# One block for attention and layers, unbounded cell writes, stores on ScalarE, and 2304 dense nodes

## The edit

Attention and layers run in one block: their semaphores are made at the start and cleared at the end, and layers waits for attention's last stores and cell writes by semaphore. GpSimd's drains at the blocks' ends are left out. The cell writes have no bounds check any more: a repeated edge, which was written out of bounds, gets a cell of its own behind the matrix. In the layers the stores and the loads of x1 are issued on ScalarE's queue, so that SyncE only streams. The third pass has 512 columns in place of 384: 2304 dense nodes, 293 columns of cells in place of 277, 16 tiles fewer to gather in each layer, 63 chunks in place of 65, and 18 node blocks in place of 17 that are dense. Dense steps before a node's product stop at a pass's edge. `DENSE_LAST` stays 56 and `LATE_CELLS` 84. The core of the diff, changes of indentation left out:

```diff
-PASS_COLS = [512, 512, 384, 384, 384]
+PASS_COLS = [512, 512, 512, 384, 384]
...
-ZEROS = 476
+ZEROS = 504
...
-    with stack:
+    with nc.Block(no_gpsimd_drain=True) as block:
...
+            nc.gpsimd.iota(m.spare[:], [[P, OWN]], base=BLOCKS * P * DENSE, channel_multiplier=1,
+                           allow_small_or_imprecise_dtypes=True)
...
-    cells = m.adj.rearrange("n d -> (n d)")[:, None]
+    cells = m.adj_all.rearrange("n d -> (n d)")[:, None]
     for j in columns:
-        pool.indirect_dma_start(cells, bass.IndirectOffsetOnAxis(ap=m.cell[:, j:j + 1], axis=0), m.times[:, j:j + 1], None,
-                                bounds_check=BLOCKS * P * DENSE - 1, oob_is_err=False).then_inc(s["built"], 16)
+        pool.indirect_dma_start(cells, bass.IndirectOffsetOnAxis(ap=m.cell[:, j:j + 1], axis=0), m.times[:, j:j + 1], None).then_inc(s["built"], 16)
...
-    nc.vector.tensor_copy(m.cell[:], m.later).then_inc(counted, 1)
+    nc.vector.tensor_tensor(m.cell[:], m.later, m.spare[:], ALU.min).then_inc(counted, 1)
...
+def layers(nc, m, a, block, s, stored):
...
         for w in sweeps:
             table_done(pool, w.l)
+            if not w.l:
+                pool.wait_ge(stored["put"], 16 * BLOCKS)
...
-            def x1_in(w, i):
-
-                if not w.final or not w.there(i):
-                    return
-                if i >= 2:
-                    sp.wait_ge(s["out"].sem, s["out"].done(i - 2))
-                else:
-                    sp.wait_ge(s["htrans"].sem, s["htrans"].done(w.slot0 - 1))
-                sp.dma_start(final_x[i % 2], block_rows(m.x1, w.block(i))).then_inc(s[f"kept{i % 2}"], 16)
-
-            def second(w, i):
-                if w.final:
-                    if w.there(i - 1):
-                        sp.wait_ge(s["out"].sem, s["out"].done(i - 1))
-                        sp.dma_start(block_rows(a["out"], w.block(i - 1)), m.l_msg[:, (i - 1) % 2, :]).then_inc(s[f"saved{(i - 1) % 2}"], 16)
-                    x1_in(w, i + 1)
-                elif w.there(i - 2):
-                    u = w.slot0 + i - 2
-                    sp.wait_ge(s["relu"].sem, s["relu"].done(u))
-                    sp.dma_start(block_rows(m.tables[w.l + 1], w.block(i - 2)), m.l_msg[:, u % 2, :]).then_inc(s[f"put{u % 2}"], 16)
-
+        sp.wait_ge(stored["put"], 16 * BLOCKS)
         sp.dma_start(m.dst_at, m.at_dram).then_inc(s["places"], 16)
+        sp.wait_ge(stored["built"], 16 * OWN)
         bunch(0)
         for w in sweeps:
             sent = 0
             table_done(sp, w.l)
-                while sent < STREAM:
-                    stream(w, sent)
-                    sent += 1
-                x1_in(w, 0)
-
-                def chunk(q):
-                    nonlocal sent
-                    i = w.slot_at(q)
-                    while sent < min(STEPS, steps_done(q - 1) + STREAM):
+            while sent < STEPS:
                     stream(w, sent)
                     sent += 1
-                    if i is not None:
-                        second(w, i)
-
-                w.walk(chunk, lambda i: None, lambda i: second(w, i))
-            for parity in range(2):
-                sp.wait_ge(s[f"saved{parity}"], 16 * ((BLOCKS + 1 - parity) // 2))
...
-                            dense((done + steps_done(q) + 1) // 2)
+                        edge = -(-done // BLOCKS) * BLOCKS
+                        some = (done + steps_done(q) + 1) // 2
+                        dense(min(some, edge) if done < edge else some)
...
+        def message_out(w, i):
+
+            if not w.final and w.there(i - 2):
+                u = w.slot0 + i - 2
+                act.wait_ge(s["relu"].sem, s["relu"].done(u))
+                act.dma_start(block_rows(m.tables[w.l + 1], w.block(i - 2)), m.l_msg[:, u % 2, :]).then_inc(s[f"put{u % 2}"], 16)
+
+        def x1_in(w, i):
+
+            if not w.final or not w.there(i):
+                return
+            if i >= 2:
+                act.wait_ge(s["out"].sem, s["out"].done(i - 2))
+            else:
+                act.wait_ge(s["htrans"].sem, s["htrans"].done(w.slot0 - 1))
+            act.dma_start(final_x[i % 2], block_rows(m.x1, w.block(i))).then_inc(s[f"kept{i % 2}"], 16)
+
+        def rows_out(w, i):
+
+            if w.final and w.there(i - 1):
+                act.wait_ge(s["out"].sem, s["out"].done(i - 1))
+                act.dma_start(block_rows(a["out"], w.block(i - 1)), m.l_msg[:, (i - 1) % 2, :]).then_inc(s[f"saved{(i - 1) % 2}"], 16)
+
         def second(w, i):
+            rows_out(w, i)
+            x1_in(w, i + 1)
+            message_out(w, i)
...
-            pool.wait_ge(s["built"], 16 * OWN)
...
-        prepare(nc, m, a)
+        attended, layered = signals(nc, "attend", ATTENDED), signals(nc, "layers", LAYERED)
+        prepared = signals(nc, "prepare", PREPARED)
+        prepare(nc, m, a, prepared, (attended, layered))
+        nc.clear_and_free_semaphores(handles_of(prepared))
         irregular = nc.values_load(m.irregular[0:1, 0:1], min_val=0, max_val=3 * CHUNKS * CHUNK + P * 3 * CHUNKS)
         with nc.If(irregular < 1):
-            attention(nc, m, a)
-            layers(nc, m, a)
+            with nc.Block(no_gpsimd_drain=True) as block:
+                attention(nc, m, a, block, attended)
+                layers(nc, m, a, block, layered, attended)
...
+        nc.clear_and_free_semaphores(handles_of(attended) + handles_of(layered))
+        nc.all_engine_barrier()
```

More of the change, by code:

```diff
@@ L136, in free, with signals, handles_of, credit @@
         return n + 1
+def signals(nc, name, sems):
+    made = {}
+    for key, buffers in sems.items():
+        sem = nc.alloc_semaphore(f"{name}_{key}")
+        made[key] = sem if buffers is None else Count(sem, buffers)
+    return made
+def handles_of(made):
+    return [c.sem if isinstance(c, Count) else c for c in made.values()]
+def credit(pool, made):
+    for c in made.values():
+        if isinstance(c, Count) and c.buffers:
+            pool.sem_inc(c.sem, c.buffers)
 def phase(nc, name, **sems):
@@ L239, in _ @@
                            allow_small_or_imprecise_dtypes=True).then_inc(s["iota"].sem, 1)
-            pool.wait_ge(s["pairs"], 16)
+            pool.wait_ge(s["fact_put"], 16)
             load_list(m.pair_first, m.pair_dram[None, :].to_broadcast([P, PAIRS]))
+            for made in later:
+                credit(pool, made)
             for t in range(TILES):
@@ new lines, in _ @@
+    def _(pool):
+        for w in sweeps:
+            table_done(pool, w.l)
+            if not w.l:
+                pool.wait_ge(stored["put"], 16 * BLOCKS)
+            for v in range(w.chunk0 * DEPTH, (w.chunk0 + WORK) * DEPTH):
+                k = v % QUADS
+                if v >= QUADS:
+                    pool.wait_ge(s["summed"].sem, s["summed"].done((v - QUADS) // DEPTH))
+                for j, t in enumerate(quad_tiles(v)):
+                    pool.indirect_dma_start(m.quad_ring[:, k, j, :], None, m.tables[w.l],
+                                            bass.IndirectOffsetOnAxis(ap=m.src[:, t:t + 1], axis=0)).then_inc(s[f"rows{k}"], 16)
@@ new lines, in _, with sweep_step, flip, turn @@
+    @block.tensor
+    def _(pe):
+        def sweep_step(w, d):
+            u = w.step0 + d
+            k, j, cols = u % STREAM, d % BLOCKS, PASS_COLS[d // BLOCKS]
+            pe.wait_ge(s[f"pair{u // 2 % HELD_PAIRS}"], pair_landed(u // 2))
+            pe.wait_ge(s["cast"].sem, s["cast"].done(u))
+            if j == 0:
+                pe.wait_ge(s["turned"].sem, s["turned"].free(w.pass0 + d // BLOCKS))
+            for half in range(2):
+                last = nc.tensor.matmul(m.ps[:, 2 + half, 0:cols], m.m_rows[:, u % HELD_ROWS, half * P:(half + 1) * P], m.a_rows[:, k, 0:cols],
+                                        start=(j == 0), stop=(j == BLOCKS - 1))
+            last.then_inc(s["streamed"].sem, 1)
+        def flip(w, q):
+            u, rows = w.chunk0 + q, lanes_of(q) * LANE
+            pe.wait_ge(s["kept"].sem, s["kept"].done(u))
+            pe.wait_ge(s["placed"].sem, s["placed"].done(u))
+            pe.wait_ge(s["merged"].sem, s["merged"].free(u))
+            for k in range(2):
+                last = nc.tensor.matmul(m.ps[:, 1, k * VIEW:(k + 1) * VIEW], m.kept_sums[0:rows, u % 2, k * P:(k + 1) * P],
+                                        m.lane_put[0:rows, u % 2, :], start=True, stop=True)
+            last.then_inc(s["flipped"].sem, 1)
+        def turn(w, i):
+            if w.final or not w.there(i):
+                return
+            u = w.slot0 + i
+            pe.wait_ge(s["h"].sem, s["h"].done(u))
+            pe.wait_ge(s["ht"].sem, s["ht"].free(u))
+            transpose_block(nc, m, 4, m.b_h).then_inc(s["htrans"].sem, 1)
+        def combine(w, i, q=None):
+            if not w.there(i):
+                return
+            n = w.block(i)
+            if w.dense(i):
+                pe.wait_ge(s["turned"].sem, s["turned"].done(w.pass0 + part_of(n * P)))
```

(275 more changed lines are left out.)

1105 lines of the change are left out of this document (400 added, 705 removed).

## What the kernel has to compute

```python
h = relu(layernorm(x))
f = h @ W_n                                  # [6250, 256], 8 heads of 32
e = leaky_relu((left(f)[src] + right(f)[dst] + edge_terms) / 3)
a = exp(e - segment_max(e, dst)[dst])
x1 = x + segment_sum(f[src] * a, dst) / segment_sum(a, dst)
h = relu(layernorm(x1))
for l in range(3):
    msg = relu(h @ pW[l] + pb[l])
    mean = segment_sum(msg[src], dst) / max(degree, 1)
    o = mean @ lW[l] + lb[l] + h @ rW[l]
    h = o / norm(o)                          # silu after the first two layers
out = x1 + layernorm(h) * ln_w + ln_b
```

## The kernel as it stood

| | |
|---|---|
| time of the profiled execution / its span | 4144.99 us / 4143.4 us |
| PE, DVE, ACT, POOL busy | 3203.7, 1548.5, 1358.7, 2525.6 us |
| attention's first gather | starts at 102.27 us, 8.23 us after the barrier wait began |
| attention, 600 to 800 us | PE busy 148.56 of 200 us, POOL 128.09 |
| 1600 to 1700 us, the last cell writes | PE busy 9.86 of 100 us, POOL 70.11, DMA share 0.02 |
| end of attention | last message activation at 1761.69 us, first gather of layers at 1767.11 us |
| layer 0, 2200 to 2400 us | PE busy 185.09 of 200 us, POOL 125.78, granted clock 0.95 |
| end of layer 2, 4000 to 4143 us | PE busy 79.83 of 143 us, granted clock 0.71 |

### One profiled run, no edit

How to read it: one execution, slowest core, us unless ns; L and a number is a source line. 1 busy time by engine, 2 the same in 40 slices (tenths; PEclk the granted TensorE clock), 3 DMA queues, 4 the chain that set the end, 5 groups by cost and what they waited for, 6 DMA issues and landing times. The chain is left out here.

```text
span 4143.4 us, 45123 instructions
## 1 busy us (share of the span) xinstructions
PE 3203.7 (77%) x12845; PEld 1883.7 (45%) x12845; DVE 1548.5 (37%) x5381; ACT 1358.7 (33%) x3235; POOL 2525.6 (61%) x2654
## 2 busy tenths in 40 slices
PE   7488777787768773468999987798999768887884
PEld 5366655565556552223444543243544323344442
DVE  5287544444445441302322223122322222433344
ACT  4355444444444441212333332132333212222220
POOL 2566666666666667266666664666666646666663
PEclk9577777777777775679999998799999888999996
DMA  7586555555555551145555553455555435556662
GB/s 208 168 263 195 155 141 157 145 147 147 145 145 151 150 150 43 32 151 148 167 166 161 173 159 104 140 156 153 176 160 174 133 113 162 170 170 183 181 181 71
DMA packets 491900, 631.28 MB, mean 152 GB/s; under 512 B 163477, under 2 KB 402096, under 8 KB 491648
## 3 DMA queue, kind: packets, MB, share of 16 engines
q0 software_dynamic: 122192, 324.68, 28.5%
q1 hardware_dynamic: 369072, 303.63, 23.9%
q10 hardware_dynamic: 384, 0.00, 0.0%
HBM read 558.00 MB, written 70.05 MB: 152 GB/s over the span
## 5 line engine op out<-in xcount | busy, mean ns | idle before, releaser
L1192 POOL DMA_INDIRECT ring<-message_table,src_index x1545 | 1467.8, 950 | 932.3 <-issue 423.7
L1276 PE MATMUL ps<-ring,attention_work 128*128 128x384 f32 (+1 forms) x2940 | 1237.8, 565 | 194.3 <-issue 140.1
L577 POOL DMA_INDIRECT ring<-attention_table,src_index x784 | 757.9, 967 | 480.9 <-issue 244.3
L1276 PEld LDWEIGHTS ps<-ring,attention_work 128*128 128x128 f32 x2940 | 574.9, 201 | 727.7 <-issue 520.5
L1794 PE MATMUL ps<-ring,one_hot 128*128 128x265 f32 x1568 | 618.1, 506 | 162.2 <-issue 160.1
L1794 PEld LDWEIGHTS ps<-ring,one_hot 128*128 128x128 f32 x1568 | 344.8, 243 | 244.0 <-issue 212.4
L1561 ACT ACTIVATE ring<-one_hot 128x384 f32<-128x384 uint8 (+1 forms) x735 | 359.6, 553 | 218.2 <-remote 133.2
L1423 DVE TENSOR_TENSOR attention_work<-attention_work,ps 128x160 f32<-128x160 f32 (+2 forms) x225 | 63.6, 295 | 828.5 <-DMA root<-in_x 649.4
L1755 PEld LDWEIGHTS ps<-attention_work 128*128 128x128 f32 x1568 | 316.6, 246 | 113.7 <-issue 42.8
L586 POOL DMA_INDIRECT dense_adjacency<-times,cell x277 | 274.8, 992 | 84.4 <-issue 84.4
L1346 PE MATMUL ps<-ring,attention_work 128*32 128x256 f32 x3090 | 288.1, 409 | 29.4 <-issue 27.1
(11 more groups left out here) (184 smaller groups left out, 3275.4 us busy)
## 6 DMA issues: line engine op xcount, KB each, us to landing
attention_work<-message_table SPq DMA_DIRECT2D x360, 256.0 KB
attention_work<-in_dst_edges SPq DMA_DIRECT2D x112, 448.0 KB
ring<-message_table,src_index POOLq DMA_INDIRECT x1545
one_hot<-dense_adjacency SPq DMA_DIRECT2D x63, 336.0 KB
one_hot<-dense_adjacency SPq DMA_DIRECT2D x42, 448.0 KB
attention_sums<-sums_out SPq DMA_DIRECT2D x112, 132.5 KB
dense_adjacency<-root SPq DMA_DIRECT2D x14, 952.0 KB
ring<-attention_table,src_index POOLq DMA_INDIRECT x784
```

The source lines that it names most:

```text
L577: pool.indirect_dma_start(m.ring[:, k, t, 0:cols], None, table, bass.IndirectOffsetOnAxis(ap=m.src[:, at:at + 1], axis=0)).then_inc(s[f"ro ...
L1192: pool.indirect_dma_start(m.quad_ring[:, k, j, :], None, m.tables[w.l], bass.IndirectOffsetOnAxis(ap=m.src[:, t:t + 1], axis=0)).then_inc( ...
L1276: last = nc.tensor.matmul(m.ps[:, 2 + half, 0:cols], m.m_rows[:, u % HELD_ROWS, half * P:(half + 1) * P], m.a_rows[:, k, 0:cols], start=(j ...
```

## On the chip

Run time went down by 1.0%.

The changed kernel took 4103.18 us (median of 7 runs, 4091.93 to 4108.04) against 4143.97 us of the kernel before in the same job: ratio 0.9897, 95% interval 0.9883 to 0.9910, so 1.0% or about 43 us less by the ratio (the medians lie 41 us apart). Run again in a later job, where the kernel before took 4174.99 us, it took 4153.78 us, ratio 0.9949 (0.9932 to 0.9965), about 21 us less. The direction is the same, the size differs from job to job. The profiled execution of the changed kernel was one of the longer ones, 4117.06 us with a span of 4115.2 us, so its trace shows 28.2 us of difference.

What follows compares the result with a forecast made beforehand. It took attention as bound by GpSimd's indirect DMAs, the layers' chunks 0 to 55 by TensorE, their ends by the node chain. Sum: 21 - 10 + 67 + 16 - 53 - 8 - 2 = +31 us, so 4176 us, range 4128 to 4203.

Steps and rivals of the forecast that it cites:

- the layers are bound by TensorE: In the layers, chunks 0 to 55: TensorE sets the pace, so added dense columns and node blocks cost their time.
- 16 more cell writes: In attention, or its tail of late writes: each write lies on the path with its whole 1.3 us, +21 us.
- no bounds check: In attention: without the check a write may come down to a gather's 1.25 us; 293 writes give back some 10 us.
- wider dense matmuls: In the layers: 128 columns more cost 0.11 us in each of 588 dense matmuls, +67 us.
- two more node blocks in the dense stretch: In each layer: two more blocks, about 3.4 us each in the first two layers, 1 us in the last, +16 us.
- two chunks fewer behind the last dense step: At each layer's end, bound by the node chain: two chunks of 8.8 us leave each layer, 53 us less.
- drains and barriers: Their removal gives about 4 us before attention and 4 us between attention and layers, 8 us less.
- stores off SyncE: In the layers: stores on ScalarE move off SyncE's loads, for which TensorE hardly waits in the steady part, 2 us less.
- the gathers saved there count only within this: At each layer's end: the saved gathers got no term beside the 53 us of two chunks fewer.
- The sentence on the other side: Dense columns fill TensorE's idle time, at most half of 67 us shows, fewer passes start late: 4125 us; chance of faster 0.25.

## Looking back

### Why the prediction was wrong

It forecast 4176 us, 31 us more; the kernel became 43 us faster in one comparison (ratio 0.9897) and 21 us in a second, later one (0.9949).

**The main cause.** In the layers the pace is set by GpSimd, which issues the gathers, and the wider third pass of dense matmuls takes 48 of them away. With 16 gathers a layer added to the kernel before, and TensorE's work untouched, it took 69 us more (ratio 1.0165, 1.0135 to 1.0194). With 128 columns added to the third pass's matmuls and the gathers untouched, 49.6 us more of TensorE's busy time cost 10 us (1.0025, 1.0011 to 1.0038). With the wider pass alone the kernel was 21 us faster (0.9949, 0.9932 to 0.9966). That one edit trades TensorE work which is nearly hidden for GpSimd work which is not.

In the traces 35 of the 47 us that the layers lost lie behind the last dense matmuls, where two chunks of gathers fewer are left, and 12 before them.

**The step that failed: "the layers are bound by TensorE".** The prediction gives no row for it; the nearest in the table ahead of it is a busy share of 92%, 185 of 200 us, in a layer that is followed by a projection. The last layer has no projection. Up to its last dense matmul TensorE has 571 us of work, against 625 in layer 0, and this stretch takes 698.1 us against 706.2. Had TensorE been the limit it would have been some 55 us shorter. The gathers are as many, and so nearly is the time. The prediction had these numbers within reach: a window over each layer shows them. From this step came +67 us for the wider columns and +16 us for the two node blocks, 83 us in all. Of the first the run with the wider matmuls alone shows 10, of the second nothing is seen.

GpSimd looked idle, 126 of 200 us busy. But a gather is 0.95 us busy and 0.30 us of "issue", and most chunks (eight gathers, whose rows TensorE then sums) have a pause of about 2 us besides: 8 x 0.95 + 7 x 0.30 + 2.0 = 11.7 us, and the chunks of the dense stretch take 11.7 to 11.9 us on average in every layer. Some pauses fall out; then 16 gathers run through and the next pause is mostly 3.1 to 3.5 us. The pause is a wait, which reads as if TensorE's work were late. It mostly was not; by the records, what came late was the signal. GpSimd's timeline of the kernel before in the last layer, under it TensorE's, and last ScalarE's, which copies the sums (start us, us, instructions, idle before):

```profile
3719.62 0.94 POOL L1192 DMA_INDIRECT ring<-message_table,src_index  x1 [0.30 <-issue]
3722.55 0.94 POOL L1192 DMA_INDIRECT ring<-message_table,src_index  x1 [1.99 <-DMA attention_work<-run_flags]
...
3713.48 0.64 PE L1346 MATMUL ps<-ring,attention_work 128*32 128x256 f32 x8
...
3722.31 0.39 ACT L1508 ACTIVATE ring<-ps 128x256 f32<-128x256 f32 x1 [4.90 <-DMA attention_work<-run_flags]
```

Counted off from the layer's start, the gather at 3722.55 is the first of chunk 33. Its rows go where those of chunk 28, five before, have been, so it waits until these are summed. The records of that chunk's sums on TensorE end at 3714.12, 8.4 us earlier and before the pause began at 3720.56. Over chunks 9 to 53 GpSimd went on a median of 4 us after such an end in layers 0 and 1, and 7 us in the last layer; in 94 of the 112 pauses among them the sums had ended before the pause began.

But the wait is real. By the trace's semaphore records TensorE's signal for chunk 28 was raised at 3722.29. ScalarE, which waits for the same signal to copy the same sums, started 0.02 us after it (the line above), and GpSimd 0.26 us after it. The label "DMA" of both waits is wrong. In the kernel before the signal comes a median of 1.7 to 1.8 us after GpSimd's last gather before a pause; with 50 us more of TensorE's work, in the run with the wider matmuls, it is 1.8 to 1.9. Behind a layer's last gather, where GpSimd issues nothing, the signal comes 0.03 to 0.05 us after the sums' end. So in layer 0, where ScalarE's copy starts 0.06 us after it:

```profile
2531.22 0.64 PE L1346 MATMUL ps<-ring,attention_work 128*32 128x256 f32 x8
...
2531.92 0.38 ACT L1508 ACTIVATE ring<-ps 128x256 f32<-128x256 f32 x1
```

So the pause hardly depends on TensorE's work and counts with GpSimd's time. Whether the signal is held up while GpSimd issues, or the sums really end later than their records (whose ends are modelled), was not tried.

The Trainium skill, page Perfetto Trace Analysis, section DMA Instruction — SWDGE (GPSIMD), says that such an instruction's end in the profile is when the last descriptor is written and not when the data has moved. The trace agrees: a gather of 128 KB and a cell write of 128 bytes are 0.95 and 0.97 us long alike, so these durations measure GpSimd's issuing and not the transfer.

**The terms of the sum.**

| term | forecast | found |
|---|---|---|
| 16 more cell writes | +21 us | +20.6 us between attention's first and last gather |
| no bounds check | -10 us | 983 ns after 992, 293 times: under 3 us |
| wider dense matmuls | +67 us | 49.6 us busier and +10 us of time alone, by the run |
| two more node blocks in the dense stretch | +16 us | nothing seen; the layers reach their last dense matmuls in 704.0, 703.6 and 694.8 us after 706.2, 709.9 and 698.1 |
| two chunks fewer behind the last dense step | -53 us | -35 us over the three layers (layer 0: 68.4 us after 82.8) |
| drains and barriers | -8 us | -2.1 us before attention, -3.0 us before the layers |
| stores off SyncE | -2 us | all parts but the wider pass together -9 us (2 to 15 less) by the run |

The attention term held because the same reading was made with the right engine: a write added between GpSimd's gathers showed its whole time. Its starting figure is coarse, though: the 50 us in which it counted 32 gathers hold 29 in the changed kernel, ahead of any write. The same reading would have served for the layers. There the sentence "the gathers saved there count only within this" kept the 48 x 1.25 = 60 us of the gathers out of the sum, and credited two chunks fewer at the end with 53 us on another ground, the chain of node work. That figure comes near the 47 us that the layers lost; it is luck, since the 12 us before the last dense matmul were not foreseen and the 35 behind it were put too high. The term for the node blocks also charged work that only moved from the end of the layer into TensorE's idle time.

Between attention and the layers the merged block did give something: from the start of the last message's activation to the first gather it is 2.4 us after 5.4. This pair of traces hides it, because the node work ahead took longer, 74.1 us from the last cell write after 70.6. That stretch varies from trace to trace, 60 to 74 us over all the runs, whatever the block; why was not tried.

**The sentence on the other side** said that the dense columns fill idle time of TensorE and gave 4125 us. That was the right mechanism, held to be the unlikely one, and too careful: half of the 67 us was still too much (10 showed), and the removed gathers were not counted.

### What to carry to other kernels

Before an engine is called the limit, compare two stretches that differ mostly in its work: a dense stretch with 55 us less for TensorE that is only 8 us shorter says that TensorE, 92% busy elsewhere, is not it. Where a wait is put down to an engine, look when its work ended and who else went on at the same moment: here, by the records, the work was done and the signal was not there. Count GpSimd's indirect DMAs with their 0.30 us of issue and their pauses, as a rate and not as a busy share. Where two engines share a job that can be split, such as dense products against gathers, moving work from the one that sets the pace to the busier-looking other can win, and a pair of runs that adds work to each alone shows which is which.

### What the runs showed of the hardware that was not expected

- An indirect DMA of 128 rows of 1 KB and one of 128 single bytes cost GpSimd the same 1.25 to 1.3 us; with and without a bounds check it was 992 and 983 ns of busy time.
- While GpSimd issues cell writes without a pause, at the end of attention, the other engines hardly move. In the kernel before TensorE then runs its matmuls singly, one in about 2.8 us, its idle time before them put down to "issue", and from 1655 to 1695 us it runs none. In the run of 44 gathers that opens the last layer, from 3347.70 us on, it goes on at first and comes singly from 3382 us on, one dense matmul in 2 to 3.5 us. TensorE's timeline in the writes, then windows (us, then busy time of PE, PEld, DVE, ACT and POOL with instructions, granted clock, DMA share, GB/s):

```profile
1605.16 0.60 PE L1794 MATMUL ps<-ring,one_hot 128*128 128x265 f32 x1 [2.59 <-issue]
1607.96 0.60 PE L1794 MATMUL ps<-ring,one_hot 128*128 128x265 f32 x1 [2.20 <-issue]
```

```profile
1600.00:1700.00 100.00, 9.86 (x20) 5.26 (x19) 1.32 (x4) 3.64 (x10) 70.11 (x73) 0.50 0.02 2
1655.00:1695.00 40.00, 0.00 (x0) 0.00 (x0) 0.21 (x1) 0.00 (x0) 28.21 (x30) 0.50 0.02 0
```

Between 1629.62 and 1702.09 us SyncE's queue issues nothing, but it had nothing to issue. The store at 1702.09 follows ScalarE's activation of the message, and the transfer issued at 1629.62 moved its data at once, at 1630.4 to 1631.0 us, beside the writes:

```profile
1629.62 1.41 SPq L1683 DMA_DIRECT2D attention_sums<-sums_out  x1
1701.66 0.40 ACT L2036 ACTIVATE block_msg<-block_msg 128x256 f32<-128x256 f32 x1
1702.09 0.34 SPq L1699 DMA_DIRECT2D message_table<-block_msg  x1
```

So it is the other engines' instructions that stand still; the DMA engines are 2% busy and free. Why, and whether TensorE's late signals in the layers have the same cause, was not tried.
